# Expert weights in ten pieces, the experts' first layer with tokens stationary, and an earlier last projection in a small vision transformer

**Trace summary.** The page is one execution under the profiler, slowest core; times in us unless marked ns, Lnnn a source line. Parts: engine busy times, 40 slices in busy tenths (PEclk is TensorE's granted clock), DMA queues, the critical chain, the costliest instruction groups (busy, mean ns, idle before and its releaser), DMA issues.

```text
span 530.4 us, 10301 instructions
## 1 busy us (share of the span) xinstructions
PE 440.2 (83%) x3372; PEld 344.1 (65%) x3372; DVE 339.2 (64%) x958; ACT 277.9 (52%) x498; POOL 195.5 (37%) x250
## 2 busy tenths in 40 slices
PE   1991155778939999999999999999999989879897
PEld 1990133344726868677686877777686767757796
DVE  6460235768717878787877878788777766743012
ACT  0330031445627676676777666676777667562212
POOL 6777225141504342525344242524344241211300
PEclk9997555786969999999999999999999999997799
DMA  7553014538952433325242432325152342000000
GB/s 172 126 145 87 8 44 113 114 91 189 297 130 64 100 76 77 89 61 121 56 104 67 97 84 65 89 64 130 45 112 67 92 89 74 5 16 0 16 20 7
DMA packets 25699, 45.14 MB, mean 85 GB/s; under 512 B 6466, under 2 KB 21624, under 8 KB 25448
## 3 DMA queue, kind: packets, MB, share of 16 engines
q1 hardware_dynamic: 23192, 41.94, 32.0%
q0 software_dynamic: 1424, 2.07, 1.8%
q10 hardware_dynamic: 1056, 0.79, 0.6%
HBM read 30.34 MB, written 12.58 MB: 81 GB/s over the span
## 4 chain that ended last, share of the span: by engine, by line
PE 60%; DVE 14%; POOL 9%; issue 7%; DMA 6%; ACT 2%; SPq 1%; POOLq 0%; DVEq 0%; ACTq 0%
PE PS L977 56%; DVE negmax L763 6%; POOL gath L424 6%; DMA parts<-room 4%; PE PS L1135 2%; DVE o L807 2%; DMA qk<-shiftT 1%; PE PS L1155 1%; POOL aw_sb L408 1%; SPq L336 1%; PE PS L1245 1%; DVE recip L805 1%; ACT probs L532 1%; DVE shift L775 1%; PE PS L1264 1%
## 5 line engine op out<-in xcount | busy, mean ns | idle before, releaser
L763 DVE TENSOR_REDUCE negmax<-PS 128x4 f32<-128x1024 f32 x96 | 116.8, 1219 | 51.2 <-PE PS L977 51.2
L977 PE MATMUL PS<-qk 96*128 96x256 bf16 (+1 forms) x768 | 120.9, 283 | 18.7 <-DMA qk<-shiftT 11.5
L532 ACT ACTIVATE probs<-PS 128x1024 f32<-128x1024 f32 x96 | 96.3, 1020 | 54.3 <-PE PS L977 54.2
L977 PE MATMUL PS<-xnT,mw_sb 96*128 96x250 f32 x384 | 100.7, 398 | 11.6 <-DVE o L807 11.0
L977 PEld LDWEIGHTS PS<-qk 96*128 96x128 bf16 (+1 forms) x768 | 71.8, 100 | 45.2 <-issue 19.1
L977 PEld LDWEIGHTS PS<-xnT,mw_sb 96*128 96x128 f32 x384 | 71.9, 203 | 21.5 <-issue 13.0
L516 ACT ACTIVATE hid<-PS,mb_sb 128x250 f32<-128x250 f32 x96 | 44.8, 466 | 59.2 <-PE PS L977 59.2
L977 PE MATMUL PS<-mw_sb,hid 128*128 128x192 f32 x384 | 74.6, 332 | 0.0
L977 PEld LDWEIGHTS PS<-mw_sb,hid 128*128 128x128 f32 x384 | 62.7, 191 | 6.8 <-issue 5.8
L977 PE MATMUL PS<-probs,vals 128*32 128x256 f32 x768 | 52.3, 390 | 0.8 <-ACT probs L532 0.7
L476 POOL TENSOR_TENSOR sc_n<-sc_n,neg_half 128x2 f32<-128x2 f32 x16 | 11.1, 692 | 88.4 <-DVE sc_n L889 88.4
(11 more groups left out here) (164 smaller groups left out, 672.8 us busy)
## 6 DMA issues: line engine op xcount, KB each, us to landing
qk<-parts SPq DMA_DIRECT2D x192, 96.0 KB, 3.0
parts<-room SPq DMA_DIRECT2D x48, 192.0 KB, 2.7
aw_sb<-in_aw SPq DMA_DIRECT2D x2, 2880.0 KB
out<-o_sb SPq DMA_DIRECT2D x16, 96.0 KB, 3.2
out<-o_sb SPq DMA_DIRECT2D x16, 91.5 KB
mw_sb<-in_mw SPq DMA_DIRECT2D x2, 576.0 KB
hid<-in_x SPq DMA_DIRECT2D x1, 768.0 KB, 6.8
zall<-aw_sb ACTq DMA_DIRECT2D x2, 384.0 KB
```

The lines of the kernel that those rows point to most:

```text
L532: nc.scalar.activation(probs[:, u % 4, :, :, :].rearrange("p a c n -> p (a c n)"), PS[:, 2 * (u % 2):2 * (u % 2) + 2, :].rearrange("p a n ...
L763: V.tensor_reduce(negmax[:, 2 * u:2 * u + 2, :], PS[:, 2 * (u % 2):2 * (u % 2) + 2, :].rearrange("p a (c n) -> p a c n", c=NC), AX.X, ALU. ...
L977: return T.matmul(o_, l, r, start=first, stop=final)
```

**Old kernel.**

- Time, median of 3 runs: 528.54 us (528.52 to 532.82)
- The profiled execution: time, span: 532.11 us, 530.4 us
- Busy: TensorE products, VectorE, ScalarE, GpSimd: 83%, 64%, 52%, 37% of the span
- One step of the loop (VectorE's `recip` at 193.64 to the one ten steps on, at 430.15 us): 23.65 us
- DMA in 125 to 150 us, where the expert weights are loaded: 0.91 of 16 engines, 255 GB/s
- DMA in a stretch of the loop, 230 to 260 us: 0.30, 73 GB/s
- Granted TensorE clock in 150 to 175, 230 to 260, 475 to 490, 490 to 505, 505 to 515 us: 0.83, 1.00, 0.77, 0.77, 1.00 of full
- Last products (span 530.4 us) end: 526.8 us
- Six transposes of 128 by 128 numbers in f32, in step 16: 0.85 us
- First expert's first layer, 24 instructions: 2.90 us

**Computes.**

```python
def tower(x):                      # 16 images, 256 tokens of 192 numbers, 12 heads
    h = patch_tokens(x)
    h = h + attention(layernorm(h))        # bitlinear qkv and projection, softmax over 256 tokens
    n = layernorm(h)
    patch_out = gelu(n[:, 6:] @ moe0_W1 + moe0_b1) @ moe0_W2 + moe0_b2     # 192 -> 768 -> 192
    cls_outs = []
    for i in range(6):                     # six class tokens of each image
        tok = n[:, i]
        a_c = PAIRS[i]                     # two ordered pairs of experts: (a, c) with a = i // 2, c = 3 + i % 2, and (c, a)
        eouts = [gelu(tok @ A1_W[a] + A1_b[a]) @ A2_W[c] + A2_b[c] for a, c in a_c]   # five experts
        g = softmax(tok @ G_W[i]);  g = g * (g > min(g));  g = g / max(sum(g), 1e-6)
        cls_outs.append(sum(e * w for e, w in zip(eouts, g)))
    return h + concatenate([stack(cls_outs, 1), patch_out], 1)
```

**Modification.** The expert weights are loaded in ten pieces of 288 KB of each tensor, one pair at the end of each step of the loop, and the small tensors at the end of step 2. In the experts' first layer the class tokens become the stationary operand and the weights stream past: experts 0 to 2 get 32 tokens each at partitions 0, 32 and 64 of the result, experts 3 and 4 get 48 each at 0 and 64, so only the tokens that an expert serves are computed. VectorE and ScalarE copy the results (`etok`), TensorE transposes them, and biases and gelus follow on tensors of two groups in place of five experts. All of this is placed among the hidden layers of the last step, ahead of the last ffn output. In step 16 the hidden layers 2 to 5 write to banks of the scores, and the projection is moved ahead of most of the ffn output. The constants of the gates are made in step 1 in place of the end, and the second layer's first half is cut to 32 tokens a product.

```diff
+
+        def hidden_bank(t, f):
+
+            return 4 + f % 2 if t != B or f < 2 else f - 2
...
-                if t == 1:
-                    expert_weights()
+                if t == LOOP - 1:
+                    expert_biases()
+                if LOOP <= t < LOOP + PIECES:
+
+                    n1, n2 = NEXP * KC * HID // PIECES, NEXP * NF * C // PIECES
+                    sp.dma_start(flat1[:, bass.ds(at(-LOOP) * n1, n1)],
+                                 aw1.rearrange("p e k n -> p (e k n)")[:, bass.ds(at(-LOOP) * n1, n1)]).then_inc(s_ew, 16)
+                    sp.dma_start(flat2[:, bass.ds(at(-LOOP) * n2, n2)],
+                                 aw2.rearrange("p e f n -> p (e f n)")[:, bass.ds(at(-LOOP) * n2, n2)]).then_inc(s_ew, 16)
...
+            def expert_zeros():
+                pool.wait_ge(pv[G - 1], B)
+                pool.memset(hexp[:, 3:5, :, :], 0.0).then_inc(s_const, 1)
+                pool.wait_ge(part_out[2], 16 * B)
+                pool.wait_ge(part_out[1], 16 * B)
+                pool.wait_ge(part_out[0], 16 * B)
+                pool.memset(etok[1], 0.0).then_inc(s_const, 1)
...
+                if t == LAST:
+                    act.wait_ge(e_h, 3)
+                    nc.scalar.copy(etok[1][64:112, :], PS[64:112, 2:4, :].rearrange("p a n -> p (a n)")[:, 0:HID]).then_inc(e_tok[1], 1)
...
+            act.wait_ge(e_b, 1)
+            both = hexp[:, 3:5, :, :].rearrange("p c f (l s b) -> p c s f l b", l=3, s=2)
+            for s in range(2):
+                last = nc.scalar.activation(both[:, s, s, :, :, :], hpre[0][:, :, :, s, :], ACT.Gelu)
+            last.then_inc(e_g, 1)
+            act.wait_ge(e_b, 2)
+            for l in range(3):
+                last = nc.scalar.activation(hexp[:, l, :, 2 * B * l:2 * B * l + B], hpre[1][:, :, B * l:B * (l + 1)], ACT.Gelu)
+                last = nc.scalar.activation(hexp[:, l, :, 2 * B * l + B:2 * B * (l + 1)], hpre[1][:, :, 64 + B * l:64 + B * (l + 1)],
+                                            ACT.Gelu)
+            last.then_inc(e_g, 1)
...
+                dve.wait_ge(e_h, 2)
+                V.tensor_copy(etok[0][0:96, :], PS[0:96, 0:2, :].rearrange("p a n -> p (a n)")[:, 0:HID]).then_inc(e_tok[0], 1)
...
+                dve.wait_ge(e_h, 4)
+                for half in range(2):
+                    last = V.tensor_tensor(hpre[0][:, 3 * half:3 * half + 3].rearrange("p f a s b -> p f a (s b)"),
+                                           PS[:, half, 0:288].rearrange("p (f a t) -> p f a t", f=3, a=3),
+                                           ab1_sb[:, 0:3, 3 * half:3 * half + 3].rearrange("p a f -> p f a").unsqueeze(3)
+                                           .broadcast_to([128, 3, 3, 2 * B]), ALU.add)
+                last.then_inc(e_b, 1)
+                dve.wait_ge(e_h, 5)
+                for half in range(2):
+                    for s in range(2):
+                        last = V.tensor_tensor(hpre[1][:, 3 * half:3 * half + 3, 64 * s:64 * s + 48],
+                                               PS[:, 2 + half, 0:336].rearrange("p (f t) -> p f t", f=3)[:, :, 64 * s:64 * s + 48],
+                                               ab1_sb[:, 3 + s, 3 * half:3 * half + 3].unsqueeze(2)
+                                               .broadcast_to([128, 3, 48]), ALU.add)
...
+            def first_layer(bank, experts):
+
+                for cols in ((0, 512), (512, HID)):
+                    for k in range(KC):
+                        for n, a in enumerate(experts):
+                            own_cls = clsT[:, k, 2 * a:2 * a + 2, :] if a < 3 else clsA[:, k, a - 3, :, :]
+                            p0, rows_ = (32 * n, 2 * B) if a < 3 else (64 * n, 3 * B)
+                            last = mm(PS[p0:p0 + rows_, bank + cols[0] // 512, 0:cols[1] - cols[0]],
+                                      own_cls.rearrange("p i b -> p (i b)"),
+                                      aw1_sb[:, a, k, cols[0]:cols[1]], k == 0, k == KC - 1)
+                last.then_inc(e_h, 1)
+
+            def first_layer_by_column(bank, i, n):
                 for f in range(NF):
-                    for k in range(KC):
-                        last = mm(PS[:, 2 * (a % 3) + f // 3, NCLS * B * (f % 3):NCLS * B * (f % 3 + 1)],
-                                  aw1_sb[:, a, k, 128 * f:128 * (f + 1)], tok[:, k, :], k == 0, k == KC - 1)
+                    last = T.transpose(PS[:, bank + f // 3, n * (f % 3):n * (f % 3 + 1)], etok[i][0:n, 128 * f:128 * (f + 1)],
+                                       ident[0:n, 0:n])
                 last.then_inc(e_h, 1)
...
+                        elif t == B:
+                            wait(pe, expd[4 if f < 4 else 5], at(0))
...
+
+                if t == LAST:
+                    normed()
+                    hidden(0)
+                    hidden(1)
+                    gates()
+                    first_layer(0, (0, 1, 2))
+                    hidden(2)
+                    pe.wait_ge(e_cls, 1)
+                    first_layer(2, (3, 4))
+                    hidden(3)
+                    pe.wait_ge(e_tok[0], 1)
+                    first_layer_by_column(0, 0, 96)
+                    hidden(4)
+                    hidden(5)
+                    pe.wait_ge(e_tok[1], 2)
+                    first_layer_by_column(2, 1, 112)
+                    ffn_out(0, 0, NF)
+                    ffn_out(1, 0, NF)
+                    return
...
+
+                if t == B:
+                    projection_in()
                 ffn_out(0, 0, 4)
                 score_t(0)
+                if t == B:
+                    projection()
                 ffn_out(0, 4, NF)
                 transpose_shift(1)
                 score_t(1)
-                projection_in()
+                if t < B:
+                    projection_in()
                 rows_of_qk()
                 score_t(2)
                 ffn_out(1, 0, 3)
-                projection()
+                if t < B:
+                    projection()
                 score_t(3)
...
+            def bias_rows(e):
+
+                mm(PS[0:NCLS * B, 4 + e, 0:C], sel[:, e, :, :].rearrange("p i b -> p (i b)"), ab2_sb[:, :], True, False)
...
+            pe.wait_ge(gelud[NF - 1], B)
+            bias_rows(0)
+            bias_rows(1)
+            pe.wait_ge(e_g, 1)
+            for f in range(NF):
+                for c in (3, 4):
+                    for l in range(3):
+                        last = mm(PS[2 * B * l:2 * B * (l + 1), 4, 0:C], hexp[:, c, f, 2 * B * l:2 * B * (l + 1)], aw2_sb[:, c, f, :],
+                                  False, f == NF - 1 and c == 4)
             last.then_inc(e_h, 1)
-
-            pe.wait_ge(e_g, 5)
-            pe.wait_ge(e_gate, 1)
-            bias_rows(1, True, False)
+            pe.wait_ge(e_g, 2)
             for f in range(NF):
                 for c in range(3):
-                    last = mm(PS[2 * B * c:2 * B * (c + 1), 7, 0:C], hexp[:, c, f, 2 * B * c:2 * B * (c + 1)], aw2_sb[:, c, f, :],
+                    last = mm(PS[2 * B * c:2 * B * (c + 1), 5, 0:C], hexp[:, c, f, 2 * B * c:2 * B * (c + 1)], aw2_sb[:, c, f, :],
                               False, f == NF - 1)
             last.then_inc(e_h, 1)
```

More of the change, by code:

```diff
@@ L142, in vit_tower @@
         clsT = sb("clsT", [96, KC, NCLS, B])
+        clsA = sb("clsA", [96, KC, 2, NCLS // 2, B])
         aw1_sb = sb("aw1_sb", [96, NEXP, KC, HID])
@@ L178, in vit_tower @@
         ocls = flat3[0:NCLS * B, n_e + n_p + C:n_e + n_p + 2 * C]
-        hpre = flat3[:, n_e:n_e + n_p].rearrange("p (a f s b) -> p a f s b", a=2, f=NF, s=3)
+        etok = [room[:, HID * i:HID * (i + 1)] for i in range(2)]
+        flat0g = gath0[:, :, :, :].rearrange("p c j n -> p (c j n)")
+        hpre = [flat0g[:, 96 * NF * 0:96 * NF].rearrange("p (f a s b) -> p f a s b", f=NF, a=3, s=2),
+                flat0g[:, 96 * NF:96 * NF + 112 * NF].rearrange("p (f t) -> p f t", f=NF)]
         logit = sb("logit", [NCLS * B, 2, NCLS])
@@ L233, in vit_tower @@
         e_h, e_b, e_g, e_fin, e_out = sem("e_h"), sem("e_b"), sem("e_g"), sem("e_fin"), sem("e_out")
+        e_tok, e_cls = sems("e_tok", 2), sem("e_cls")
         block = ctx.enter_context(nc.Block())
@@ L267, in vit_tower @@
         LOOP, LAST = 3, B + 1
+        PIECES = B - 6
         def steps(eng, body):
@@ L319, in _, with expert_biases @@
                 sp.dma_start(zoct[:, :, e, :], z2[T2 * e:T2 * (e + 1), :, :]).then_inc(s_zall, 16)
-            def expert_weights():
+            def expert_biases():
                 sp.wait_ge(s_wt, 8)
@@ L324, in expert_weights @@
                 sp.wait_ge(s_zall, 16 * (B + 10))
-                sp.dma_start(aw1_sb[:, :, :, :], aw1).then_inc(s_ew, 16)
-                sp.dma_start(aw2_sb[:, :, :, :], aw2).then_inc(s_ew, 16)
                 sp.dma_start(ab1_sb[:, :, :], ab1).then_inc(s_ew, 16)
@@ L426, in _, with class_masks @@
             pool.wait_ge(s_g0, 16 * NC * GP)
+            def class_masks():
```

(110 more changed lines are left out.)

**Effect.** The kernel now needs 4.2% less time.

The changed kernel takes 508.39 us, the median of four executions (507.41 to 518.20); the kernel before took 530.52 us in four executions (528.52 to 532.82). The ratio is 0.9575, with an interval of 0.9508 to 0.9642; an execution more than 1.5% above the fastest of its kernel, here that of 518.20 us, is left out of every ratio. The profiled execution after took 508.39 us with a span of 506.5 us, 23.9 us less than the span of before. The two profiles give nearly the same busy shares; what differs is the stretch around the burst of weights, the end, and TensorE's clock there.

A forecast was written before the change was run, and what follows sets the result against it. TensorE was taken to set the pace. From 528.5 us: burst -9.9, pieces +3.0, experts' first layer -6.4, earlier projection -1.4, clock -1.0, which gives 512.8 us, range 506 to 519.

The forecast's parts named there:

- The burst: Two steps around the 5.76 MB load of weights: without the stall behind it, 9.9 us leave the path.
- The price of the pieces: Ten loop steps: pieces of weights delay the shift rows, 0.3 us a step remains, 3 us back.
- The experts' first layer: At the end: two groups at 5.7 us and twelve transposes at 1.7 replace the old layer, 6.4 us saved.
- The earlier projection: Last projection: eight ffn output instructions ahead of it in place of 18, about 1.4 us less after the copy.
- The clock: Before the last hidden layer: TensorE idles less, so part of the half-clock stretch may go, 1 us less.
- The rival outcome: Ten loop steps: pieces hold up the shift rows by 2.2 us each, costing 22 us, time 532 us; slower: chance 0.03.

**Why the prediction was right in its range and wrong in two terms.**

The prediction put 512.8 us (506 to 519), 15.7 us less than the 528.5 it set out from; 508.39 was measured, 22.1 us less than the 530.52 beside it, and the spans of the two profiled executions differ by 23.9 us. The main cause of the gain is two things: the stall behind the burst of weights (5.76 MB loaded at once) is gone, 9.65 us, and the experts' first layer is shorter, 6.90 us. The third is TensorE's clock in the last two steps: 6.60 us between the two profiled executions, and about 5 by the medians, which is an estimate: 22.1 less 9.65, 6.90 and 1.46 (the earlier projection), and 0.7 that was lost elsewhere. That the result lies 4.4 us under the forecast comes from a price that was not paid and from the clock, and the clock is in part luck: one of the four executions of the changed kernel took 518.20 us.

**The burst: right.** It was to give back 9.9 us. The two steps around the burst went from 57.25 to 47.60 us. Over all traces they took 57.25 to 59.24 us in the five with the burst and 46.58 to 48.20 in the three with pieces. The kernel before with nothing but the weights in pieces took 519.74 beside 528.59 us, a part of which may be the clock's: its tail was 51.6 us in place of 55.3.

**The price of the pieces: too high.** It was put at 0.3 us in each of ten steps, the rest of a delay of about 2.3 us, since the shift rows (small rows that the attention's products need) were said to have no slack behind their issue. The pieces do hold up the store of parts behind them, but in front of the issue of the shift rows the sync engine waits for ScalarE's copy of them: 51.2 us in 190 to 420 us before, 26.9 us after. The delay came out of that wait. Steps took 23.7 us as before; from VectorE's third `recip` (one in each step) to its last it was 305.46 us before, 305.43 with the pieces alone, and 305.90 in the changed kernel. The step that failed is the estimate that part of a delay survives where more slack stands ahead of the issue than the delay is long. Nor is it shown that nothing was left behind the issue: TensorE does not stand idle ahead of the product that needs the rows.

**The experts' first layer: right.** It was to save 6.4 us. With useless transposes in TensorE's gaps, which held the clock at full in both, the tail (from the `recip` of step 16 to the end) took 48.69 us with the old first layer and 41.79 with the new one: 6.90 us, 0.3 of it from the second layer, which was to stay as long. The first three experts' 24 instructions took 2.78 us; one after the other they would take 8.5 us, an estimate by the 0.177 us that 192 columns took. That narrow products at separate column groups run together is what the Trainium skill says in "TensorE: Matmul & The Clock Gate", Part 3, with 2.38 times for three groups of 32; the trace agrees in kind, and by the estimate it is about 3 times here.

**The earlier projection: right in its order, and worth more.** It was to save 1.4 us. The tail of the changed kernel (40.33 us, clock 0.99) is 1.46 us shorter than that of the filled kernel with the new first layer and the old projection. Alone it gave 0.6 us by the medians, 0.3 to 3.1 by the ratio, and 1.46 lies within that. With the projection put back to its old place the changed kernel took 513.68 us beside 508.39. Its tail is 7.67 us longer than the changed kernel's, and what the order of work leaves of that, 6.2 us, is clock (0.86 against 0.99).

**The clock: the failing term.** The prediction counted 1 us for a shorter half-clock stretch. In the profile of before the clock fell to half (1.2 GHz) in step 16 and again in step 17, and 24 instructions of hidden layers, not all of them at half, took 8.65 and 8.56 us; at full clock (2.4 GHz) they take 5.30. The same kernel with useless transposes in the gaps, and no other change, had a tail of 48.69 us at full clock in place of 55.29. So between the profiles the tail's 14.96 us are 6.60 of clock, 6.90 of first layer and 1.46 of projection. By whole executions the clock is worth less: the gaps filled alone took 1.4 us off the median (528.59 to 527.17), 1.0 to 4.7 by the ratio.

The runs tie the fall to idle time of TensorE, but show no fixed rule. By the one trace of each kernel:

| TensorE's gaps | half clock in |
|---|---|
| step 16: 0.68, 0.76 and 1.08 us before the hidden layers | 4 of 6 traces |
| step 17: 2.8 us, transposes, 0.67 us | 4 of 4 |
| step 17: 1.15 us, transposes, 0.67 us | 1 of 2 |
| filled, no gap over 0.82 us | 0 of 4 (two steps of two kernels) |

The hidden layers of step 16 are the clearest case: the same instructions with the same gaps ahead took 8.65 us before, 5.30 us after, and 5.30 us in the kernel before with only the weights in pieces, whose last two steps are those of before. So that part of the gain is not owed to the change's order of work. The Trainium skill bears on this in "TensorE: Matmul & The Clock Gate", Part 1: the clock follows recent activity that the chip watches on a period of its own, which does not begin with the kernel, so the number of products at the low clock differs from run to run of one kernel. The page says the last of a kernel's first products; the traces agree in kind for its last steps, and the executions of before alone spread from 526.60 to 532.67 us. How often the clock falls in each place was not measured; the 6.60 us are the difference of two profiled executions, and the one before, of 532.11 us, was 1.6 to 3.6 us over the medians of its kernel.

**What the prediction did not see: a fall of the clock can cost the new first layer more.** Its order saves 6.90 us, but of five executions of the kernel with the new first layer alone three took 522.57 to 527.28 us and two 534, longer than any of before (up to 532.82). In the profile of the longest the clock stayed at half from 493.9 to 517 us, through the hidden layers, the first layer's narrow products (32 or 48 tokens) and the transposes; before, it came back within the hidden layers. With the gaps filled four executions took 517.96 to 521.42 us, with a granted clock of 0.924 to 0.930 over the whole span in place of 0.900 to 0.921. In another run, with weights in pieces and the late projection, the clock came back after about nine microseconds, so the narrow products do not always hold it down, and what does is not shown. Nor is the changed kernel safe from a lower clock: its execution of 518.20 us had a granted clock of 0.913, the three others 0.929 to 0.933. What the lower clock took from the span, by an estimate (the share of full speed that was missing, times the span), is 44.9 us against 33.9 to 36.0: 8.9 to 11.0 more, about as much as the execution was longer (9.8 to 10.8). It has no trace, so where the clock fell in it is open.

The rival outcome, 532 us by shift rows that come 2.2 us late in every step, did not come about: the steps of the loop took 23.7 us as before.

**What to carry to other kernels.**

Cut a large load that shares a queue with small, urgent ones into pieces over many steps, and look for the wait that stands ahead of the urgent issue: slack there takes up the delay for nothing. Before work is placed behind a gap of TensorE, read the granted clock of that stretch: a fall costs half the speed of all that follows until it comes back, and a few useless products in the gap, which TensorE would otherwise spend idle, can hold the clock up. When parts of a change meet at such a gap their gains need not add up, so time them together as well as alone, and do not price a stretch from one trace if its clock differs between executions.

**What the runs showed of the hardware that was not expected.**

In one execution the clock stayed at half for 23 us while TensorE showed 22.95 of 23 us as busy, with narrow products and hidden layers by turns, and came back at the ffn output. And 18 and 5 transposes of the identity ahead of the last hidden layers, with 5 and 7 a step earlier, left the tail at a clock of 1.00 in the traces of both kernels that had them, where without them it was 0.88 and 0.72. In the second of these kernels every execution with them (517.96 to 521.42 us) was shorter than any without (522.57 to 534.15 us).
